# Second attention: one head per 64-row tile, with six product rows in one contraction

### What is the reference?

```python
qm = _split_heads(q @ Wq.T + bq)
km = _split_heads(k @ Wk.T + bk)
vm = _split_heads(v @ Wv.T + bv)
scores = jnp.einsum('bnlh,bnph->bnlp', qm, km) / np.sqrt(HEAD_DIM)
scores = jnp.where(mask, scores, MASK_FILL)
attn = jax.nn.softmax(scores, axis=-1)
out = jnp.einsum('bnlp,bnph->bnlh', attn, vm)
```

### What does the change do?

A 64-row tile now holds one head. Per head dimension it has eight rows: six products of a query piece with a key piece (query pieces 1, 2, 3 with the first key piece, 1, 2 with the second, 1 with the third), and two rows of ones, which carry the two parts of the maximum. One matmul of 64 columns a head replaces three of 128 columns a pair of heads. The maxima use 64x64 tiles, four to a step, instead of two of 64x128. Key pieces are stored to DRAM and loaded from there into each row that needs them, instead of moved from SBUF to SBUF. Queries are projected for two batches at a time in the setup slots, evicted by VectorE and split by GpSimd. `fill_row` becomes bfloat16.

```diff
+KEY_SLOTS = ((1, 2, 3), (4, 5), (6,))
+QUERY_PIECE = (1, 1, 2, 3, 1, 2, 1, 1)
...
-            def move_keys(x, i):
+            def store_key(x, i):
+                if i == 0:
+                    moved(sp, x - 2)
+                sp.wait_ge(part_ready[i], x + 1)
+                sp.dma_start(kd[x % 2, i], k_part[i][:, :]).then_inc(keys_stored[i], 16)
+
+            def load_key(x, i):
                 if i == 0:
                     scored(sp, x - 3)
-                sp.wait_ge(part_ready[i], x + 1)
-                for a in range(PAIRS):
-                    sp.dma_start(keys[x % 3][i::4, a, 0:N_CTX], k_part[i][a::PAIRS, :]).then_inc(keys_moved[x % 2], 16)
+                stored(sp, x, i)
+                for slot in KEY_SLOTS[i]:
+                    sp.dma_start(keys[x % 3][slot::8, :, 0:N_CTX], kd[x % 2, i].rearrange("(r g) n -> r g n", g=HEADS)).then_inc(keys_moved[x % 2], 16)
...
-            def queries_rest(x):
...
+            def split_queries(w):
+                emptied(pool, "queries", 2 * w, 1)
+                if w >= 2:
+                    emptied(pool, "top", 2 * w - 3, 0)
+                past = [past_piece[:, i:i + 1].unsqueeze(2).broadcast_to([P, HEADS, 2 * S]) for i in range(2)]
+                step(pool.tensor_tensor(q_part[:, :, :], q[:, :, :], past[0], ALU.mult))
+                step(pool.tensor_tensor(q[:, :, :], q[:, :, :], q_part[:, :, :], ALU.add))
+                step(pool.tensor_tensor(q_part[:, :, :], q[:, :, :], past[1], ALU.mult))
+                pool.tensor_tensor(qb_top[w % 2][:, :, :], q[:, :, :], q_part[:, :, :], ALU.add).then_inc(qb_top_ready, 1)
...
+            def project_queries(x, i):
+                out = bank(turn["queries", x, i])
+                for n in range(PAIRS):
+                    last = pe.matmul(out[:, n * P:(n + 1) * P], wq[:, PAIRS * i + n, :], xnT[:, x * S:(x + 2) * S], start=True, stop=True)
+                last.then_inc(s_full, 1)
+
+            def four_scores(k, x, a, c, w, at):
+                now = slice(x % 2 * S, (x % 2 + 1) * S)
+                for u in range(2):
+                    for t in range(2):
+                        rows = slice(64 * t, 64 * t + 64)
+                        last = pe.matmul(ps_s[64 * u:64 * u + 64, (k + t) % BANKS, at:at + w], qb_top[x // 2 % 2][rows, 2 * a + u, now],
+                                         keys[x % 3][rows, 2 * a + u, c:c + w], start=True, stop=True)
+                        if u == 1:
+                            yield last
...
-                for a in range(PAIRS):
-                    for i in range(3):
-                        for t in range(2):
-                            rows = slice(64 * t, 64 * t + 64)
-                            last = pe.matmul(ps_e[0:r, k % 2, t, a * P:(a + 1) * P], keys[b % 3][rows, a, j * P:j * P + r],
-                                             flat(qb[b % 2][i][rows, a, :, :]), start=(i == 0), stop=(i == 2))
+                need(pe, e_free, k - 1)
+                for g in range(HEADS):
+                    for t in range(2):
+                        rows = slice(64 * t, 64 * t + 64)
+                        last = pe.matmul(ps_e[0:r, k % 2, t, g * S:(g + 1) * S], keys[b % 3][rows, g, j * P:j * P + r],
+                                         qb[b % 2][rows, g, :], start=True, stop=True)
...
-                    if j == 1 and 2 <= b + 2 < B:
+                    if j == 0 and 2 <= b + 2 < B:
                         first_part(b + 2)
-                    if j == 4 and 2 <= b + 2 < B:
+                    if j == 3 and 2 <= b + 2 < B:
                         second_part(b + 2)
...
+            def take_queries(x, i):
+                heads = slice(PAIRS * i, PAIRS * (i + 1))
+                need(dve, qb_top_ready, x // 2)
+                dve.tensor_tensor(q[:, heads, :], bank("queries", x, i).rearrange("p (g n) -> p g n", g=PAIRS), over(bq[:, heads], 2 * S),
+                                  ALU.add).then_inc(s_free, 1)
```

More of the change, by code:

```diff
@@ L1899 @@
 PAIRS = 4
+HEADS = 2 * PAIRS
 SLOTS = 2 * NCH
+KEY_SLOTS = ((1, 2, 3), (4, 5), (6,))
+QUERY_PIECE = (1, 1, 2, 3, 1, 2, 1, 1)
 SETUP = {0: ("max", 0), 1: ("vals", 0), 2: ("max", 1), 3: ("sums", 0), 4: ("max", 2), 5: ("vals", 1), 6: ("max", 3),
-         7: ("vals", 2), 8: ("max", 4), 9: ("vals", 3), 10: ("max", 5), 12: ("max", 6), 13: ("max", 7), 14: ("max", 8),
+         7: ("vals", 2), 8: ("max", 4), 9: ("vals", 3), 10: ("max", 5), 11: ("queries", 0), 12: ("max", 6), 13: ("max", 7), 14: ("max", 8), 15: ("queries", 1),
          16: ("max", 9), 17: ("keys", 0), 18: ("max", 10), 19: ("keys", 1), 20: ("max", 11), 21: ("keys", 2),
@@ L1906 @@
 FIRST = dict(enumerate([*[("max", i) for i in range(13)], ("vals", 0), ("vals", 1), ("top", 0), ("vals", 2), ("vals", 3),
-                        *[("keys", i) for i in range(len(PIECES))]]))
-BATCH_OF = {"max": 1, "vals": 1, "top": 1, "keys": 3, "sums": -1}
+                        *[("keys", i) for i in range(len(PIECES))], ("queries", 0), ("queries", 1)]))
+BATCH_OF = {"max": 1, "vals": 1, "top": 1, "keys": 3, "sums": -1, "queries": 3}
 def setup_at(b, v):
@@ L1914, in setup_at @@
     x = b + BATCH_OF[kind] if kind else -1
-    if kind == "sums" and x % 2 == 0:
+    if kind == "sums" and x % 2 == 0 or kind == "queries" and x % 2 == 1:
         return None, 0, 0
@@ L1927, in setup_turns @@
         turn["x", 0, g], n = n, n + 1
+        if g == 0:
+            for i in range(2):
+                turn["queries", 0, i], n = n, n + 1
     for i in range(len(PIECES)):
@@ L1958, in cross_attention_1 @@
         m = Memory(nc, stack, "xa1")
-        wq, bq = m.sb("wq_pieces", [P, PAIRS, P]), m.sb("bq_pieces", [P, PAIRS])
+        wq, bq = m.sb("wq_rows", [P, HEADS, P]), m.sb("bq_rows", [P, HEADS])
         bk = m.sb("bk", [P, 1])
@@ L1962, in cross_attention_1 @@
         bv, bo = m.sb("bv", [P, D]), m.sb("bo", [P, D])
-        own_pair = m.sb("own_pair", [P, 2])
+        kd = nc.dram_tensor("xa1_keys_by_head", (2, 3, P, N_CTX), BF16, kind="Internal").ap()
+        past_piece = m.sb("past_piece", [P, 2])
         nm = Norm(m)
@@ L1966, in cross_attention_1 @@
         xnT = m.sb("xnT", [P, NT * P])
-        q = m.sb("q", [P, PAIRS, NT * P])
         ctxT = [m.sb(f"ctxT{u}", [P, N_CTX]) for u in range(2)]
         mask_row = [m.sb(f"mask_row{u}", [P, N_CTX], U8) for u in range(2)]
-        mask_col = m.sb("mask_col", [P, B, NCH], U8)
         key_fill = m.sb("key_fill", [P, B, NCH])
-        fill_row = m.sb("fill_row", [P, N_CTX])
+        fill_row = m.sb("fill_row", [P, N_CTX], BF16)
         kf = m.sb("kf", [P, N_CTX])
@@ L1975, in cross_attention_1 @@
         k_part = [m.sb(f"k_part{i}", [P, N_CTX], BF16) for i in range(3)]
-        keys = [m.sb(f"keys{u}", [P, PAIRS, NK], BF16) for u in range(3)]
+        keys = [m.sb(f"keys{u}", [P, HEADS, NK], BF16) for u in range(3)]
         vals = [m.sb(f"vals{u}", [P, NCH, 8, 32]) for u in range(2)]
-        q_rest = m.sb("q_rest", [P, PAIRS, 2, S])
-        qb_top = [m.sb(f"qb_top{u}", [P, PAIRS, 2, S], BF16) for u in range(2)]
-        qb = [[m.sb(f"qb{u}{i}", [P, PAIRS, 2, S], BF16) for i in range(3)] for u in range(2)]
+        q, q_part = m.sb("q", [P, HEADS, 2 * S]), m.sb("q_part", [P, HEADS, 2 * S], BF16)
+        qb_top = [m.sb(f"qb_top{w}", [P, HEADS, 2 * S], BF16) for w in range(2)]
+        qb = [m.sb(f"qb{u}", [P, HEADS, S], BF16) for u in range(2)]
         prob = [m.sb(f"prob{u}", [P, H * S]) for u in range(3)]
         junk = m.sb("junk", [P, 2, 512])
+        mask_col = junk[:, 0, 0:B * NCH // 4].bitcast(U8).rearrange("p (b j) -> p b j", b=B)
         tops = m.sb("tops", [P, 2 * PAIRS, len(PIECES)])
@@ L2009, in cross_attention_1 @@
         qb_top_ready = m.sem("qb_top_ready")
-        qb_rest_ready = m.sem("qb_rest_ready")
+        keys_stored = [m.sem(f"keys_stored{i}") for i in range(3)]
         top_ready = m.sem("top_ready")
@@ L2017, in cross_attention_1 @@
         N_CONSTS = 8
-        N_PRESETS = 16 * 5
-        MOVES = 16 * PAIRS * 3
+        TOP_ROWS = (0, 8)
+        N_PRESETS = 16 * 8
+        MOVES = 16 * sum(map(len, KEY_SLOTS))
         def need(eng, sem, value):
@@ L2031, in moved, with stored @@
                 eng.wait_ge(keys_moved[x % 2], MOVES * (x // 2 + 1))
+        def stored(eng, x, i):
+            need(eng, keys_stored[i], 16 * (x + 1))
         def emptied(eng, kind, x, i):
@@ L2037, in scored @@
         def scored(eng, b):
-            need(eng, e_full, QUERIES + NCH * (b + 1) if b >= 0 else 0)
+            need(eng, e_full, NCH * (b + 1))
         @block.sync
@@ L2043, in load_consts @@
             def load_consts():
-                for dst, src in ((wq[:, :, :], "L1_xattn_WqT3"), (bq[:, :], "L1_xattn_bq3"), (wv[:, :], "L1_xattn_WvT"),
-                                 (wo[:, :], "L1_xattn_WoT"), (own_pair[:, :], "own_pair"), (mask_col[:, :, :], "mask_col")):
+                for dst, src in ((wq[:, :, :], "L1_xattn_WqT6"), (bq[:, :], "L1_xattn_bq6"), (wv[:, :], "L1_xattn_WvT"),
```

(127 more changed lines are left out.)

3 lines of the change are left out of this document (removed).

### What does the profiler show before the change?

The page is one execution under the profiler, slowest core; times in us unless marked ns, Lnnn a source line. Parts: engine busy times, 40 slices in busy tenths (PEclk is TensorE's granted clock), DMA queues, the critical chain, the costliest instruction groups (busy, mean ns, idle before and its releaser), DMA issues. The chain is left out here.

```text
span 1787.9 us, 55555 instructions
## 1 busy us (share of the span) xinstructions
PE 1522.7 (85%) x23067; PEld 1052.7 (59%) x23067; DVE 1217.7 (68%) x3859; ACT 780.1 (44%) x1079; POOL 537.3 (30%) x344
## 2 busy tenths in 40 slices
PE   5887786978779569999999999999999999968537
PEld 3555454645445236767676666767676767744427
DVE  4555555678753658888787888788887878556513
ACT  2333212234333225656565656556565656510214
POOL 0001100015312235445353535444453535110044
PEclk9999886998769779999999999999999999989669
DMA  7797002000000512122221312122222212000275
GB/s 289 292 361 267 14 1 66 0 1 1 0 1 0 197 54 98 62 94 77 80 95 63 104 56 102 63 95 64 93 83 74 97 60 81 4 10 1 74 264 181
DMA packets 62821, 161.66 MB, mean 90 GB/s; under 512 B 12914, under 2 KB 33045, under 8 KB 62240
## 3 DMA queue, kind: packets, MB, share of 16 engines
q1 hardware_dynamic: 61088, 155.23, 24.7%
q0 software_dynamic: 1504, 3.17, 0.5%
HBM read 112.80 MB, written 6.66 MB: 67 GB/s over the span
## 5 line engine op out<-in xcount | busy, mean ns | idle before, releaser
L2342 ACT ACTIVATE xa_prob<-xa_ps_e,xa_key_fill 128x1024 f32<-128x1024 f32 (+1 forms) x416 | 458.5, 1113 | 366.3 <-PE xa_ps_e L2219 364.4
L2379 DVE CUSTOM_DVE_ANT_0 xa_junk<-xa_ps_s,xa_fill_row 128x512 f32<-128x512 f32 x768 | 490.4, 687 | 73.3 <-PE xa_ps_s L2181 35.0
L2219 PEld LDWEIGHTS xa_ps_e<-xa_qb,xa_keys 64*128 64x128 bf16 x9984 | 289.5, 95 | 115.5 <-issue 51.8
L2219 PE MATMUL xa_ps_e<-xa_qb,xa_keys 64*128 64x128 bf16 x9984 | 349.3, 217 | 9.3 <-DVE xa_qb L2403 8.6
L2232 PE MATMUL xa_ps_o<-xa_prob,xa_vals 128*32 128x192 f32 (+1 forms) x3328 | 203.9, 333 | 0.5 <-ACT xa_prob L2342 0.4
L2181 PE MATMUL xa_ps_s<-xa_keys,xa_qb_top 64*128 64x512 bf16 x768 | 148.2, 383 | 22.5 <-DVE xa_tops L2379 11.6
L2096 POOL TENSOR_TENSOR xa_k_rest<-xa_kf,xa_k_part 128x1601 f32<-128x1601 f32 x32 | 103.6, 3237 | 181.0 <-ACT xa_k_part L2318 181.0
L2126 POOL TENSOR_SCALAR xa_fill_row<-xa_mask_row 128x1601 f32<-128x1601 uint8 x32 | 48.9, 1529 | 309.3 <-DVE xa_top_parts L2396 298.0
L2160 PE MATMUL xa_ps_s<-xa_ctxT,xa_wkT 128*128 128x512 f32 (+1 forms) x256 | 123.8, 573 | 21.0 <-DMA xa_ctxT<-in_ctxT 21.0
L2365 DVE SCALAR_TENSOR_TENSOR xa_kf<-xa_ps_s,xa_bk,xa_mask_row 128x512 f32<-128x512 f32 (+1 forms) x128 | 80.6, 632 | 69.2 <-PE xa_ps_s L2160 69.0
L2166 PE MATMUL xa_ps_s<-xa_wvT,xa_ctxT 128*128 128x128 f32 (+1 forms) x832 | 124.6, 289 | 0.0
(11 more groups left out here) (354 smaller groups left out, 2387.5 us busy)
## 6 DMA issues: line engine op xcount, KB each, us to landing
xa_keys<-xa_k_part SPq DMA_DIRECT2D x384, 100.1 KB, 2.5
xa_ctxT<-in_ctxT_by_chunk SPq DMA_DIRECT2D x16, 1601.0 KB, 9.5
xa_ctxT<-in_ctxT SPq DMA_DIRECT2D x32, 800.5 KB, 4.8
xa_ctx<-in_ctx SPq DMA_DIRECT2D x32, 768.0 KB
moe_weights<-in_L_ffn_w SPq DMA_DIRECT2D x23, 578.0 KB, 5.7
xa_mask_row<-in_mask_row SPq DMA_DIRECT2D x32, 200.1 KB, 5.1
xa_vals<-in_vals_row SPq DMA_DIRECT2D x2, 1664.0 KB, 11.5
moe_sorted_x<-moe_empty_row SPq DMA_DIRECT2D x1, 2967.0 KB
```

The lines of the kernel that those rows point to most:

```text
L2219: last = pe.matmul(ps_e[0:r, k % 2, t, a * P:(a + 1) * P], keys[b % 3][rows, a, j * P:j * P + r], flat(qb[b % 2][i][rows, a, :, :]), start ...
L2342: act.activation(prob[u % 3][0:r, :], flat(ps_e[0:r, k % 2, :, :]), ACT.Exp, bias=key_fill[0:r, b, j:j + 1], scale=SCALE).then_inc(e_free, 1)
L2379: dve.tensor_tensor_reduce(spare[:, 0:w], src[:, 0:w], fill_row[:, c:c + w], 1.0, -3.0e38, ALU.add, ALU.max, tops[:, PAIRS * t + a, piece: ...
```

### How long did it take before?

| | |
|---|---|
| time, median of 3 | 1790.73 us (1782.14 to 1792.51) |
| profiled execution | 1789.68 us, span 1787.9 us |
| TensorE busy (matmul) | 1522.7 us, 85% |
| VectorE busy | 1217.7 us, 68% |
| ScalarE busy | 780.1 us, 44% |
| GpSimd busy | 537.3 us, 30% |
| exponentials of the stage, first to last start | 664.1 to 1567.3 us, 416 of them |

### What did the forecast say?

TensorE was taken to bound the second attention (28.2 us a batch, 32 batches): 92 to 129 us back on scores, net 20 more for query projections, so 72 to 109, of which 70 counted; 1720 us predicted, range 1680 to 1785.

### Did it help?

The edit cost 1.6% of the run time.

The changed kernel took 1815.01 us (median of 4 runs, 1808.86 to 1827.80) against 1787.56 us for the kernel before, a ratio of 1.0164 (95% interval 1.0097 to 1.0230): slower by 1.0 to 2.3%, where 1720 us had been forecast.

The account below looks back on a forecast made before the run.

Parts of the forecast that it names:

- The score products lose 92 to 129 us of TensorE.: Second attention's score products: 16 instead of 24 weight loads and matmuls a chunk, giving TensorE back 92 to 129 us over 416 chunks.
- the four 64x64 tiles overlap: Maxima in the second attention: four 64x64 tiles run overlapped, so they were priced as before.
- The query projections: Wide matmuls at the start (about 17 us) become 32 groups at 1.16 us: TensorE net 20 us more, VectorE 22 us more.
- the 72 to 109 forecast: TensorE's total fall in the second attention, score products' saving less the query projections' net cost: 72 to 109 us.
- TensorE, busy 97%, sets the pace, and I count on 70 us.: Second attention: TensorE, busy 291 of 300 us, sets the pace; 70 us of its saving arrives, about 2.2 a batch.
- The start is about even.: Start of the second attention: it gains the ScalarE query copies and loses a trip through DRAM, about even.
- The strongest way to slower is late keys, about 1815 us.: Key transfers in the second attention: three stores and six loads take 21.6 us a batch; maxima wait for late keys, about 1815 us.
- That sum, 28 us of transfers: Transfers of one second-attention batch: key stores and loads of 21.6 us, with the context and mask 28 us.
- The chance of slower, 0.13: Whole kernel: chance 0.13 of slower by over 1%, beside 0.78 for faster by over 1% and 0.09 for within 1%.

### Why was the prediction wrong?

**Main cause.** The key pieces, which now go through DRAM and into six rows a head dimension, cost more than the shorter score products gave back. Their transfers grew from 1.2 to 3.6 MB a batch, and they cost time through the context load (the 800 KB of context rows of one batch), which shares the DMA engines with them. With the context asked for one batch earlier, and all bytes kept, the kernel fell from 1815.0 to 1782.8 us; with the key transfers cut to a quarter from the fourth batch on it fell to 1783.8 us. The late start is the second cost, 18 us in the traces. The balance, from the profiles: from the first to the last exponential of the stage the kernel without late contexts takes 24.5 us less than the kernel before (878.7 against 903.2); late contexts and masks take back 33, the start takes 18; that is 26.5 us slower, against 27.5 measured. The distance from the forecast gain of 70 us is some 97 us: 45 of gain that did not come, 33 of late contexts and masks and 18 of the start; the forecast set the last two at nothing.

**How the context sets the pace.** There are two context buffers. A load can be issued only when the values of the batch that held the buffer are projected, and the key projection needs it some 6.8 us later (issued at 1105.46 us, needed at 1112.28, in one batch of the kernel before). Before, it landed in 4.8 us; with the key stores and loads in flight it takes 8.4. The batch is then three legs: up to the last value projection (10.3 us in one batch of the changed kernel's trace), from there to the key projection, which is the load (7.7), and from there to the next batch (10.7). With VectorE's reductions halved these were 9.9, 7.8 and 10.7 us in one batch, at the same granted clock of 1.00, and that kernel took 1823 us. On each DMA engine the descriptors of one issuing engine's queue are taken in ring order, says the Trainium skill, "DMA: Bandwidth & Descriptors", "Queues, rings and completion order". The trace fits that without showing it: the context is issued by SyncE behind a 400 KB store and lands in 8.4 us, and in 4.7 when the key transfers are a quarter.

**"The score products lose 92 to 129 us of TensorE."** Right. A chunk's scores went from 0.63 to 0.34 us up to the next weight load, 0.29 us over 416 chunks, 121 us. That the four 64x64 tiles overlap was right too: four matmuls of 512 columns in 0.41 us, where two took 0.38. The query projections cost what they were priced at, 1.16 us a group on TensorE and 0.69 on VectorE. All in all TensorE's busy time between the exponentials fell by some 80 us (an estimate from 833 and 750 us busy of 860, over 903 and 912 us), within the 72 to 109 forecast.

**"TensorE, busy 97%, sets the pace, and I count on 70 us."** This step failed first, by size. With a third of the score products left out of the kernel before, by the prediction's price 92 us of TensorE, the middle (first to last exponential) fell by 41 us. With VectorE's reductions halved there, by estimate 205 us of VectorE, it fell by 31. The kernel before was bound by both in turn: with the third left out, TensorE's wait for the reductions rose from 4.9 to 38 us. The busy share misled: TensorE was busy 291 us of 300, and over half of a saving on it was off the path. The Trainium skill, "Trainium Kernel Development and Optimization", "Performance Expectations", calls matmul busy time "a bad metric for how close a kernel is to roofline, because matmuls are pipelined". No run here measures the distance to the roofline, so this case does not test that sentence. Of the 41 us that the shorter products gave the kernel before, the changed kernel keeps 24.5 once its contexts are early; it also has the query projections in its slots, priced at 37 us of TensorE and 22 of VectorE, and what they cost in time was not tried alone.

**"The start is about even."** Failed. It became 18 us later. Loading constants in place of the first two batches' keys, without storing pieces first, brought the first exponential 10.5 us forward. The prediction set a trip through DRAM against ScalarE's query copies; the trip is three in a row, each store waited for. The other 7.4 us match a first key transfer that is issued 7.4 us later, behind larger presets; that was read from the traces and not tried.

**"The strongest way to slower is late keys, about 1815 us."** The number was met, the mechanism was not, so the match is luck. The keys landed in time: between 700 and 1560 us nothing waits for them. Their transfers took the time from another one with less slack, the context, which the prediction used only as a yardstick for the rate and as a part of the sum. That sum, 28 us of transfers in a batch of 28.2, does not give 1815 us by itself, and it was high: the DMA engines were busy 0.63 of a batch of 29.2 us, some 18 us. The forecast set the transfers at nothing as long as they fit into the batch; the runs showed that one of them can be late long before the sum is full. The chance of slower, 0.13, was too low for a transfer load whose own estimate filled the batch.

### What carries over to other kernels?

Before adding traffic, list every other transfer with its issue, its landing and its first use, and look for the one with the least slack: here 6.8 us for a load that took 4.8. A share of DMA time well under one did not show it: over the same 300 us the kernel that asked for the context a batch earlier had the DMA engines busy 0.66 of the time, the changed kernel 0.62, and the first was 32 us faster. And where two engines hand PSUM banks to each other, price a saving on one by leaving that much work out on the chip, not by its busy share: here an estimated 92 us on TensorE were worth 41.

### What did the hardware show that was not expected?

Sixteen weight loads of 64x128 with matmuls of 64 columns took 0.29 us. Less one load of 0.096 us, over 15 gaps, that is 13 ns from one to the next, where 24 with matmuls of 128 columns took 0.67 us, 25 ns by the same sum.

An 800 KB load went from 4.8 to 8.4 us to landing when the core's mean traffic rose from 84 to 161 GB/s, although that is far from the most this core moved: one slice of the changed kernel's page, in another stage, shows 350 GB/s.
